# The squares of A written to DRAM in sixteen copies, each read by eight partitions

**Profile.** One profiled execution on the slowest core, in us unless ns is written; L12 is line 12 of the kernel. 1 busy time (PEld: TensorE's weight loads), 2 busy tenths in 40 slices (PEclk: granted clock), 3 DMA queues, 4 the chain that ended last, 5 costly groups with the idle time before them and its releaser, 6 DMA issues.

```text
span 3323.0 us, 56605 instructions
## 1 busy us (share of the span) xinstructions
PE 3113.7 (94%) x12743; PEld 1748.2 (53%) x12743; DVE 2983.0 (90%) x4816; ACT 2962.9 (89%) x2179; POOL 2511.2 (76%) x1284
## 2 busy tenths in 40 slices
PE   8999999999999999999999999998999999999998
PEld 4555555554555555555555555554545555555544
DVE  6999999998889999999999999898888888899888
ACT  8999989898888989999999999898888888889886
POOL 6887877777777778778777777777777777777776
PEclk9999999999999999999999999999999999999999
DMA  9999999999999999999999999999999999999996
GB/s 262 262 266 259 257 258 257 251 243 235 239 241 250 255 260 261 257 256 260 260 257 252 246 251 256 250 245 236 237 242 243 243 241 243 244 245 245 242 241 161
DMA packets 258203, 822.87 MB, mean 248 GB/s; under 512 B 28688, under 2 KB 61456, under 8 KB 258192
## 3 DMA queue, kind: packets, MB, share of 16 engines
q1 hardware_dynamic: 258192, 822.76, 103.5%
HBM read 814.25 MB, written 8.39 MB: 248 GB/s over the span
## 4 chain that ended last, share of the span: by engine, by line
DMA 68%; POOL 13%; issue 12%; POOLq 3%; PE 2%; SPq 1%; DVE 1%; ACT 0%; DVEq 0%; ACTq 0%
DMA sq_wide<-squares 57%; POOL factor L280 13%; DMA squares<-adj_sq 11%; POOLq L269 3%; PE filt_ps L574 1%; SPq L187 1%; POOL x_bd L257 1%; PE z_ps L569 0%; DVE product L388 0%; POOLq L279 0%; SPq L197 0%; DVE y_now L396 0%; POOLq L257 0%; ACT soft L501 0%; POOL rstd L259 0%
## 5 line engine op out<-in xcount | busy, mean ns | idle before, releaser
L280 POOL TENSOR_TENSOR factor<-sq_wide,rft 128x1024 f32<-128x1024 f32 x1024 | 2400.7, 2369 | 566.1 <-DMA sq_wide<-squares 522.6
L574 PE MATMUL filt_ps<-h,weights_sb 64*128 64x512 f32 x8192 | 2574.3, 609 | 80.8 <-ACT h L510 68.3
L388 DVE SCALAR_TENSOR_TENSOR product<-filt_ps,b_col,factor 128x512 f32<-128x512 f32 x2048 | 1517.8, 744 | 297.4 <-POOL factor L280 214.7
L574 PEld LDWEIGHTS filt_ps<-h,weights_sb 64*128 64x128 f32 x8192 | 1232.2, 186 | 901.4 <-issue 486.8
L569 PE MATMUL z_ps<-gauss,weights_sb 64*128 64x512 f32 x4096 | 1414.7, 616 | 100.7 <-ACT soft L501 84.6
L396 DVE TENSOR_REDUCE y_now<-product 128x4 f32<-128x512 f32 x2048 | 1381.9, 678 | 0.0
L501 ACT ACTIVATE soft<-z_ps,weights_sb 128x2048 f32<-128x2048 f32 x512 | 1001.5, 1956 | 72.6 <-PE z_ps L569 68.5
L510 ACT ACTIVATE h<-soft 128x2048 f32<-128x2048 f32 x512 | 971.8, 1898 | 0.2
L569 PEld LDWEIGHTS z_ps<-gauss,weights_sb 64*128 64x128 f32 x4096 | 553.6, 188 | 543.4 <-issue 354.8
L490 ACT ACTIVATE sq<-dist_wide,weights_sb 128x1024 f32<-128x1024 f32 x512 | 586.1, 1145 | 158.7 <-DMA dist_wide<-distances 150.3
L495 ACT ACTIVATE gauss<-sq 128x1024 f32<-128x1024 f32 x512 | 534.3, 1044 | 0.1
(11 more groups left out here) (41 smaller groups left out, 293.2 us busy)
## 6 DMA issues: line engine op xcount, KB each, us to landing
sq_wide<-squares SPq DMA_DIRECT2D x512, 1024.0 KB, 20.3
dist_wide<-distances SPq DMA_DIRECT2D x1024, 256.0 KB, 16.2
x_sb<-x_t SPq DMA_DIRECT2D x64, 64.0 KB, 12.8
adj_sb<-distances SPq DMA_DIRECT2D x64, 64.0 KB, 19.2
squares<-adj_sq SPq DMA_DIRECT2D x64, 64.0 KB, 18.4
out_t<-out_sb SPq DMA_DIRECT2D x64, 64.0 KB, 20.6
weights_sb<-weights SPq DMA_DIRECT2D x1, 545.5 KB, 6.4
```

Source lines behind the costliest of these rows:

```text
L280: nc.gpsimd.tensor_tensor(factor[:, n % R_RING, :, :].rearrange("p u (c j) -> p u c j", c=GROUPS), sq_wide[:, p % RING, :, n % 2, :].rearr ...
L388: nc.vector.scalar_tensor_tensor(out=product[:, c, :], in0=filt_ps[:, c, :], scalar=b2_col[:, 0:1], in1=factor[:, n % R_RING, c % 2, :], o ...
L574: return nc.tensor.matmul(filt_ps[:, c, :], w2_sb[rows, :], h[rows, buf, c, :], start=first, stop=not first)
```

**Timings so far.**

- time, median of 3 runs: 3310.23 us (3275.36 to 3351.26)
- the profiled execution: time / span: 3324.85 us / 3323.0 us
- PE busy: 3113.7 us (94%)
- DVE busy: 2983.0 us (90%)
- ACT busy: 2962.9 us (89%)
- POOL busy: 2511.2 us (76%)
- DMA: 822.87 MB, mean 248 GB/s, 9 tenths or more in 39 of 40 slices
- HBM read / written: 814.25 MB / 8.39 MB

**Reference program.**

```python
h = relu(layernorm(x))
g  = exp(coeff * (A[:, :, :, None] - offsets) ** 2)       # 64 Gaussians of each distance
h1 = softplus(g @ W1.T + b1) - ln2                        # [b, i, j, 128]
Wf = (h1 @ W2.T + b2) * A[..., None]
rf = h @ Wa.T                                             # [b, j, 128]
y  = einsum('bjf,bijf->bif', rf, Wf * A[..., None])       # so the filter is weighted with A * A
out = x + (softplus(y @ Wd1.T + bd1) - ln2) @ Wd2.T + bd2
```

**Modification.** The internal tensor holds, for each batch, 16 copies of the 64 KB of squares, one copy every 65,536 + 4,352 bytes. The store writes all of them in one transfer: its source is repeated 16 times, and its pieces are rows of 512 B (128 partitions x 16). The load of a pair's squares becomes two transfers of 512 KB, one for each half u (one piece of 4 KB to a partition); partitions 8c to 8c+7 read copy c. What POOL waits for is counted accordingly (two transfers to a pair). The pieces that land in SBUF, and all computation, are as before.

```diff
+COPIES = 16
+COPY_PAD = 1088
...
-    squares = nc.dram_tensor("squares", (B, QUARTERS, 2, QT, HALF), fp32, kind="Internal").ap()
+    squares = nc.dram_tensor("squares", (B, COPIES, N * N + COPY_PAD), fp32, kind="Internal").ap()
...
             def store_squares(b):
                 sp.wait_ge(adj_squared, b + 1)
-                flat = squares[b, :, :, :, :].rearrange("k u t (r e) -> (k u t r) e", e=N)
-                sp.dma_start(flat, adj_sq[:, :]).then_inc(squares_stored, 16)
+                to = squares[b, :, 0:N * N].rearrange("c (r e) -> r c e", e=N)
+                sp.dma_start(to, adj_sq[:, None, :].broadcast_to([P, COPIES, N])).then_inc(squares_stored, 16)
 
             def load_squares(b, p):
                 t = 2 * (p % 2)
-                sp.dma_start(sq_wide[:, p % RING, :, :, :],
-                             squares[b, p // 2, :, t:t + 2, :].partition_broadcast(P)).then_inc(sq_in[p % RING], 16)
+                for u in range(2):
+                    first = ((p // 2 * 2 + u) * QT + t) * HALF
+                    source = squares[b, :, first:first + 2 * HALF].unsqueeze(1).broadcast_to(
+                        [COPIES, P // COPIES, 2 * HALF])
+                    sp.dma_start(sq_wide[:, p % RING, u, :, :], source).then_inc(sq_in[p % RING], 16)
...
-                pool.wait_ge(sq_in[p % RING], loads_of(b, p, 1))
+                pool.wait_ge(sq_in[p % RING], loads_of(b, p, 2))
```

**After the run.** Change in run time: +7.5%.

The changed kernel takes 3548.28 us (median of 4 runs, 3522.09 to 3570.57) against 3310.78 us (4 runs, 3275.36 to 3351.26): a ratio of 1.0753, 95% interval 1.0626 to 1.088 (taken over the faster runs of each kernel alone, so it is not quite the quotient of the medians). It is slower by some 238 us.

What follows compares the result with a forecast made beforehand. The prediction took the full DMA engines to set the pace, with PE and ACT close behind. It summed 3310 + 225 (store, some 3.5 us a batch times 64) - 45 (read relief) = 3490 us, range 3150 to 3700.

Steps and rivals of the forecast that it cites:

- The price of the store: In the full DMA queues, 1,920 more 512 B packets a batch at 16 to 66 ns cost 2 to 8 us a batch.
- its stretch of 10 us: Early stretch used to price small packets: 16 engines spent at most 160 us on 1,129 packets, 581 of 4 KB.
- lie on the chain: The store delays the chain, since the next batch's squares are asked for only when it has landed; no separate size.
- the half-width loads of distances: In the DMA reads, distance transfers are the slow ones (219 GB/s against 408 early), and the change leaves them alone.
- The small relief of the reads by the copies: Sixteen copies speed the reads of squares a little, about 45 us in all.
- The way to the other side: Copies lift 256 GB/s towards 300, saving some 7 us a batch, ending about 3160 us; faster by over 2%: 0.33.
- the floor that PE and ACT set: If faster reads pay for the copies, PE and ACT set the end, at about 3160 us.
- the crowding of one place in DRAM: In the steady state, 128 reads of one piece crowd one place of DRAM; copies would save some 7 us a batch.

Runs made afterwards that it cites:

- the fast kernels: Kernel before plus one wait, 3175.72 us; or sixteen-copy store with 128-reader loads from copy 0: one transfer 3183.72, fifteen copies shortened 3178.65, two transfers 3182.55 us.
- the shortened copies: Against the kernel before: sixteen-copy store, copies 1 to 15 written with only 128 of each 512 B, loads from copy 0; 3178.65 us, ratio 0.9678.

**Why the prediction was right or wrong.**

The prediction (3490 us, slower at 0.55) was right in its direction and near in time: the ratio is 1.0753, 3548 us. Its account of the steps was right in part only, and that the sum came so near is partly luck. It took the old rate for given because the reads were thought untouched; the rate stayed because the new form of the load took back what the store alone would have given.

**The main cause of the outcome.** The change adds 62.9 MB of writes to DMA queues that are already full, and the rate does not move: 822.87 MB at 248 GB/s before, 885.83 MB at 249 after, which is 253 us for the bytes, against 238 measured. The rate could have moved. With the same store and the squares read from one copy in one plain transfer, the kernel took 3184 us at 279 GB/s, faster than before. What prevents it is the form of the changed load: two kernels with the store, the same addresses and the same split into two transfers took 3183 us when the source counts its readers in one dimension of 128, and 3690 us when it counts them as 16 groups of 8. Reading sixteen copies in that form instead of one takes it from 3690 to the measured 3548; why is open. In steps: the store -110 us (3294 to 3184), the split nothing, the 16 x 8 form +508, the copies -142; that is 256 us from medians of different chips, where the two kernels side by side differ by 238. The steps depend on their order. The 16 x 8 form beside the old store of one copy cost nothing (3295 us), since the reads of the kernel before were slow already; and with the changed load in place it is the store that costs, 395 us with one copy read (3295 to 3690) and 250 us with sixteen (3299 to 3548; the former reads the copies of batch 0 throughout).

**The price of the store** was put at 2 to 8 us a batch, with 3.5 as the likeliest (225 us). As a load on engines that stay at the old rate this held: its 512 B packets took 30 ns each, within the 16 to 66 that were worked out, and cost 210 us of each engine's time, and beside the changed load the store was worth 250 us. As a statement on the store itself it failed: alone it gains 110 us. (The working took the engines' time in its stretch of 10 us as at most 160 us, where the view has 101.5% of that, and counted packets of 4 B among the small ones; neither moves the term by much.) The store was also said to lie on the chain because the next batch's squares wait for its landing. The landing is 0% of the chain that ended last in the changed kernel; what lies on it is SP, held up at the issues behind the store (43%, of which 35 for the loads of squares).

**That the half-width loads of distances hold the rate down, and that the change leaves them alone,** was half right. In the fast kernels the rate alternates between about 400 GB/s and 225, and the distances go to 64 partitions at a time. By the Trainium skill's page "SBUF — State Buffer", section "Door 1: The DMA port swizzle (why [64,N] ≈ [32,N])", 64 neighbouring partitions reach only 8 of 16 ports, and the trace agrees in size: about half the rate. The step missed that the change does touch the reads: it writes their source in a form that keeps 4 KB packets at 268 to 285 ns in the mean where 160 ns is possible. Right at the start this is plain: from 18 to 25.5 us the rate was 408 GB/s before and 234 after, and the two halves of the first pair of squares, 512 KB each, landed 2.2 us after each other, the 16 landings of each half within 1.3 us. So the engines were together, and the form itself was slow.

The Trainium skill's page "DMA: Bandwidth & Descriptors", section "The descriptor swizzle", deals out a transfer to 128 partitions so that each engine has one port to itself. The 160 ns of a 4 KB packet (25.6 GB/s, times 16 about 410) agree with that. That the 16 x 8 form gives each engine 8 neighbouring partitions, so that two engines meet at one port, would explain the near doubling of a packet's time; it is an inference, since no record here names a packet's port.

**The small relief of the reads by the copies** (45 us) was mis-sized both ways: beside the old store nothing (3299 us with copies, 3295 without); beside the new store and the 16 x 8 form 142 us (3690 against 3548).

**The way to the other side** named about 3160 us as the floor that PE and ACT set. The floor is real: four kernels end between 3176 and 3184 us. The road to it was wrong. It is not the crowding of one place in DRAM, as that step had it: the four all read one copy. With the plain load it is whether the 16 DMA engines work on the same transfer at the same time. The evidence is the kernel before with one wait added, which lets the queue run empty once a batch: 3176 us against 3359, with the same transfers, bytes and addresses. Before, 2% of the 4 KB packets took under 180 ns; with the wait, 47%. And the 16 landings of a batch's output, taken as one for each engine, lay 11.0 us apart before and 2.4 us with the wait. The changed kernel does not lack this: there they lie 1.6 us apart. Its engines are together, and it is slow by the form of its load.

What is shown is that a pause in the issues brings the engines together and the fast packets back, and that a store of many packets does so (2.4 us apart) where one of equal bytes in few packets does not (12.1 us apart). How the many packets do it is open. SP is held up behind them (6.19 us for one issue), but with the few long packets single issues were held up by as much (6.1 us), without gain. In the changed kernel hold-ups reach 16.8 us; the engines are together, and hardly any packet is fast (3%), so a pause is not enough where the form of the load is slow.

**What to carry to other kernels.**

When a broadcast load is rewritten, keep the 128 destination partitions as one dimension of the source; grouping the readers cost 508 us here beside the sixteen-copy store, with every byte and address equal (and nothing beside the store of one copy, where the reads were slow already). When the DMA engines read full in every slice, look at the time of single packets before taking the rate as a limit: packets spread around 270 ns, with hardly any at the 160 ns that the first stretch shows, say that the reads could be faster, but not why: they looked the same with the engines out of step and with the slow form. How far apart the landings of one transfer lie tells the two cases from each other (11 us and 1.6 us here). Where they lie far apart, one wait that lets the queue run empty (3359 to 3176 us here) is a cheap trial before any rearrangement of data; where they lie close, look at the form of the transfers.

**What the runs showed of the hardware.**

- A full DMA queue has two rates for the same transfers. With the engines out of step (11 to 12 us between the first and the last landing of one transfer), nearly all 4 KB packets take about 270 ns and the core moves 250 GB/s; in step (2.4 us), they split into some of 160 ns and some of about 290 ns, and 279 GB/s go through. The kernel before starts in the fast way (408 GB/s from 18 to 25.5 us) and has lost it by about 50 us: from there to 90 us only 3% of its 4 KB packets take under 180 ns. The landings of its stores of squares drift apart meanwhile: 2.3 us at the first, 6.0 at the third (94 us), 9.1 at the eighth (337 us).
- A load to 128 partitions whose source is written as 16 groups of 8 readers moved 512 KB of squares in 2.1 to 2.2 us, with one dimension of 128 in 1.4 us (from the start of one half's landing to that of the next), with the engines together in both.
- In the kernels with the sixteen-copy store, 512 B packets took 27 ns in the median and 30 in the mean (40 and 41 in the kernel before, which has few), and the 128 B packets of the shortened copies 13 ns: in these kernels the price of small packets is small.
- The kernel before scatters by 3260 to 3423 us and once 3520; the four fast kernels by 3173 to 3193 us. Among kernels with the plain load the scatter went away where the engines came into step.
- One issue of a transfer by SP, 0.38 us as a rule, took up to 16.8 us behind the sixteen-copy store: an issue is not free behind such a store, and what SP has still to issue waits with it (ACT's wait for distances grew from 150.3 to 396.9 us).
